# Recutting a pairwise-product kernel into passes of 128, 128, 256, 256, 256 rows

**Profile.** One profiled execution on the slowest core, in us unless ns is written; L12 is line 12 of the kernel. 1 busy time (PEld: TensorE's weight loads), 2 busy tenths in 40 slices (PEclk: granted clock), 3 DMA queues, 4 the chain that ended last, 5 costly groups with the idle time before them and its releaser, 6 DMA issues.

```text
span 427.9 us, 12416 instructions
## 1 busy us (share of the span) xinstructions
PE 402.8 (94%) x4612; PEld 280.7 (66%) x4612; DVE 307.5 (72%) x336; ACT 265.7 (62%) x1731; POOL 241.9 (57%) x260
## 2 busy tenths in 40 slices
PE   4588998969999999999999999999999999999997
PEld 3347888745767676767666767667667698974442
DVE  0125878666899999899999998899989878970000
ACT  1415689483597776575967765749587577761222
POOL 5777777777777777777777777777771000000000
PEclk9779999998999999999999999999999999999999
DMA  6897111123343333444333443333343200000000
GB/s 191 294 333 271 30 28 31 30 49 62 77 82 75 75 79 80 78 88 85 76 73 78 86 80 76 77 79 78 76 78 61 52 19 2 3 2 2 0 0 0
DMA packets 74110, 32.48 MB, mean 76 GB/s; under 512 B 59745, under 2 KB 67761, under 8 KB 74050
## 3 DMA queue, kind: packets, MB, share of 16 engines
q1 hardware_dynamic: 65314, 22.24, 20.7%
q0 software_dynamic: 8192, 8.40, 10.3%
q10 hardware_dynamic: 544, 1.05, 0.7%
HBM read 25.37 MB, written 6.30 MB: 74 GB/s over the span
## 4 chain that ended last, share of the span: by engine, by line
PE 69%; ACT 9%; issue 7%; DVE 7%; DMA 4%; POOL 3%; SPq 0%; DVEq 0%; ACTq 0%
PE t_ps L526 30%; PE acc L545 19%; PE t_ps L580 10%; PE t_ps L520 7%; ACT bprod L750 6%; DVE prod L658 5%; DMA gathered<-tbl_dram,idx 2%; ACT mixed L699 2%; POOL gathered L471 2%; PE tp L495 1%; PE tp L490 1%; DVE turned L680 1%; POOL xb L471 1%; DVE bprod L643 1%; ACT xt L699 1%
## 5 line engine op out<-in xcount | busy, mean ns | idle before, releaser
L658 DVE TENSOR_TENSOR prod<-t_ps,xt 128x1024 f32<-128x1024 f32 (+1 forms) x202 | 217.5, 1114 | 56.2 <-PE t_ps L526 51.3
L471 POOL DMA_INDIRECT gathered<-tbl_dram,idx x224 | 211.4, 944 | 68.3 <-issue 66.4
L526 PE MATMUL t_ps<-xt,kres 64*128 64x256 f32 (+1 forms) x2000 | 204.0, 347 | 11.3 <-ACT xt L699 4.6
L750 ACT ACTIVATE bprod<-bprod 128x64 f32<-128x64 f32 x768 | 183.9, 242 | 27.6 <-DVE bprod L643 25.0
L526 PEld LDWEIGHTS t_ps<-xt,kres 64*128 64x128 f32 x2000 | 159.2, 189 | 54.2 <-issue 22.8
L750 ACT ACTIVATION_READ_ACCUMULATOR bprod<-bprod 128x1 f32 x768 | 144.2, 188 | 0.0
L545 PE MATMUL acc<-prod,sel 128*32 128x256 f32 (+1 forms) x2000 | 99.3, 343 | 0.0
L545 PEld LDWEIGHTS acc<-prod,sel 128*32 128x32 f32 x2000 | 56.6, 110 | 36.6 <-issue 14.4
L643 DVE TENSOR_TENSOR bprod<-t_ps,xb 128x1024 f32<-128x1024 f32 x48 | 57.4, 1211 | 9.0 <-PE t_ps L520 5.2
L699 ACT ACTIVATE mixed<-xt 64x256 f32<-64x256 f32 (+2 forms) x140 | 55.2, 395 | 1.5
L520 PE MATMUL t_ps<-kres,xt 64*128 64x256 f32 x384 | 48.8, 383 | 0.7 <-ACT xt L699 0.5
(11 more groups left out here) (26 smaller groups left out, 56.1 us busy)
## 6 DMA issues: line engine op xcount, KB each, us to landing
kres<-kres_dram SPq DMA_DIRECT2D x9, 768.0 KB, 5.9
squares_dram<-turned SPq DMA_DIRECT2D x160, 32.0 KB
xt<-squares_dram SPq DMA_DIRECT2D x40, 128.0 KB
gathered<-tbl_dram,idx POOLq DMA_INDIRECT x224
squares_dram<-turned SPq DMA_DIRECT2D x64, 16.0 KB
xt<-squares_dram SPq DMA_DIRECT2D x16, 64.0 KB
pij<-w_pair_dram ACTq DMA_DIRECT2D x1, 512.0 KB, 4.2
pij<-w_dram ACTq DMA_DIRECT2D x1, 512.0 KB, 5.2
```

The lines of the kernel that those rows point to most:

```text
L471: pool.indirect_dma_start(out=block_tile(b)[:, t, DIM * half:DIM * (half + 1)], out_offset=None, in_=tables[f], in_offset=bass.IndirectOff ...
L526: mm = pe.matmul(t_ps[:, i % TBUFS, h, s * rows:(s + 1) * rows], kres[64 * h:64 * h + 64, (first + s) * P:(first + s + 1) * P], xt[64 * h: ...
L658: last = nc.vector.tensor_tensor(to[:, :, s:s + at, :], t[:, :, s:s + at, :], factors(i, s, at), ALU.mult)
L750: last = nc.scalar.activation(x, x, ACT.Copy, accum_out=b_sums[:, p % 2, t, row:row + 1])
```

**Starting point.**

| What | Value |
|---|---|
| Time, median of 3 runs | 429.95 us (429.74 to 430.0) |
| Time of the profiled execution | 429.69 us |
| Its span in the profile | 427.9 us |
| TensorE matmul busy | 402.8 us (94%) |
| VectorE busy | 307.5 us (72%) |
| ScalarE busy | 265.7 us (62%) |
| GpSimd busy | 241.9 us (57%) |
| Chain that ended last, by engine | PE 69%, ACT 9%, issue 7%, DVE 7%, DMA 4%, POOL 3% |

**Computes.**

```python
e = jnp.stack([tbl_0[ids[:, 0]], ..., tbl_31[ids[:, 31]]], axis=1)      # 1024 x 32 x 64
rows, cols = np.triu_indices(32, k=1)                                    # 496 pairs
p, q = e[:, rows, :], e[:, cols, :]
pij = jnp.einsum('bpe,dpe,bpd->bp', p, kernel, q)                        # kernel: 64 x 496 x 64
z = pij @ W.T + b                                                        # W: 256 x 496
h = jnp.concatenate([z, dense_ctx], axis=1)                              # dense_ctx: 1024 x 16
h = jnp.maximum(h @ W_top1 + b_top1, 0.0)                                # 272 x 512
h = jnp.maximum(h @ W_top2 + b_top2, 0.0)                                # 512 x 256
y = h @ W_top3                                                           # 256 x 1
```

**Change tried.** The passes become 128, 128, 256, 256, 256 rows. `xt` is laid out anew (512 columns per block, with the fourth pass after the second, and the fifth after the third). All blocks from the second pass on are turned by VectorE; TensorE turns those of the first pass alone. In passes of 256 rows, where a group of four B steps makes two B tiles, the second of them no longer follows the first, but comes after four other tiles. The model looks three tiles ahead instead of six for a turn that is due, and the places of the `mixed` copies and of the transfers into `xt` are adapted.

```diff
-PASS_ROWS = (128, 256, 256, 256, 128)
+PASS_ROWS = (128, 128, 256, 256, 256)
...
-XT_AT = (0, 128, 384, 0, 256)
-XT_AFTER = (None, None, None, 1, 1)
-XT_ROWS = 640
+XT_AT = (0, 128, 256, 0, 256)
+XT_AFTER = (None, None, None, 1, 2)
+XT_ROWS = 512
...
-MACROS = [(p, s, HALF // PASS_ROWS[p]) for p in range(NPASS) for s in range(0, NSTEPS, HALF // PASS_ROWS[p])]
+B_APART = 4
+
+
+def macros():
+    out = []
+    for p in range(NPASS):
+        k = HALF // PASS_ROWS[p]
+        held = []
+        for s in range(0, NSTEPS, k):
+            if k == 2 and STEPS[s][0] == "B" and STEPS[s - 1][0] == "B" and not held:
+                held = [(p, s, k)] + [None] * B_APART
+                continue
+            out.append((p, s, k))
+            if held:
+                held.pop()
+                if len(held) == 1:
+                    out += held
+                    held = []
+        assert not held
+    return out
+
+
+MACROS = macros()
...
-TURNED = BLOCKS + 8
+TURNED = BLOCKS
...
     for i in range(NM):
-        ahead = needs(min(i + 6, NM - 1))
+        ahead = needs(min(i + TBUFS, NM - 1))
...
-    at = max(first - (4 if p else 1), PLACE[p * BLOCKS + 4 * w + 3], MIX_USES[n - 2][3] + 1 if n > 1 else 0)
+    at = max(first - (4 if p else 1), min(first, PLACE[p * BLOCKS + 4 * w + 3]), MIX_USES[n - 2][3] + 1 if n > 1 else 0, max(MIX_AT, default=0))
...
             for b in range(TURNED, NB):
                 move_out(b)
-                behind = int(tiles_in(b) == 1)
-                if b - behind >= TURNED and tiles_in(b - behind) == tiles_in(b):
-                    move_in(b - behind)
+                if tiles_in(b) > 1:
+                    move_in(b)
+                else:
+                    if b > TURNED and tiles_in(b - 1) == 1:
+                        move_in(b - 1)
+                    if b == NB - 1 or tiles_in(b + 1) > 1:
+                        move_in(b)
                 if b % BLOCKS == 0 and b // BLOCKS >= 2:
                     load_dense(b // BLOCKS - 2)
-            move_in(NB - 1)
```

**Forecast.** TensorE was taken to set the time from 40 us on. From 430 us, 6 us for the hole at the change of passes and 2 us for spread B tiles gave 422 us, 8 times in 10 between 417.5 and 427.5.

**Effect.** The edit cost 2.4% of the run time.

The changed kernel takes 440.19 us (median of 4 runs, 439.6 to 441.57) beside 429.88 us for the kernel before (also four runs by now): a ratio of 1.0245, 95% interval 1.0217 to 1.0272. It is slower by 10.3 us. The profiled execution took 441.57 us, its span is 439.7 us.

A forecast was written before the change was run, and what follows sets the result against it.

The forecast's parts named there:

- the hole is a matter of supply: Change from first to second pass: TensorE waits for gathers, then turning through DRAM; earlier gathering gives back 6 us.
- The first eight blocks of the second pass: Second pass: these blocks leave TensorE's transposes and ScalarE's copies; counted within the 6 us expected back.
- The B tiles apart: 256-row passes: spreading single B tiles evens VectorE's and ScalarE's load, ending 3.8 us of VectorE idling; about 2 us gained.
- The turns on VectorE: Mostly first pass: 64 turns instead of 56 cost VectorE about 3 us, where it has time to spare.
- The rival of the forecast: Second and third passes: SyncE's queue delays blocks, turns stall VectorE; costs 9 us more than the 6 saved, 433 us; slower 0.10.

**Why the prediction was wrong.**

The prediction was 422 us (417.5 to 427.5), faster with a chance of 0.86; the kernel takes 440.19 us, 2.45% more than before.

**The main cause.** TensorE waits 17.5 us for blocks that had long been gathered but were not yet in `xt`; before, it was 1.8 us. Two things on the way from the gather to `xt` make them late: the places of the turns in VectorE's fixed order, and behind them SyncE's queue, which a block of two tiles holds for 4.3 to 5.3 us, while its gathers take 5.0. The first is shown. With nothing changed but the places of the turns, 5 us earlier throughout, the ratio to the kernel before fell from 1.0245 to 1.0126; with 10 us from the third pass on the kernel took 431.75 us, a ratio of 1.0103, and the waits were 7.8 us. So the places are worth about half of the loss, or somewhat more. The second is read from the traces. With a look-ahead of six tiles the turns of blocks 3 to 8 of the third pass came 4 to 12 us sooner, blocks 4 to 7 left SyncE's queue within 1 us of the same moments, since the blocks ahead of them were turned as late as before, and the kernel took 438.93 us, not told apart from 440.19. Late blocks also feed on each other: one of the third pass had landed at about 129.9 us and was turned at 149.0, behind a product that came late because TensorE had waited 3.95 us for an earlier block.

**The step that failed: the hole is a matter of supply, it closes when the second pass is gathered before it is needed, and 6 us come back.** The gathers were indeed early: they ran at the same 1.25 us a call, and VectorE never waited for one before a turn. But the forecast took a gathered block for a usable one. In the second pass and up to the ninth block of the third lie some 6 to 19 us between landing and turn, and then 6.8 us for the way through DRAM where SyncE's queue is free, 12 us for the ninth block of the second pass, where it is not. With the gathers of the third pass starting 8 us sooner and the order kept, the kernel took 441.6 us, no faster. The cause given for the old hole was only in part right, too: of the 6.0 us that TensorE waited in 60 to 100 us before, 1.8 were for a transfer and 1.7 for a product of VectorE, which itself stood 4.2 us behind a gather; 2.5 were for ScalarE's copies. Those 6 us did go, but 4.9 us of new waits came in their place. At the end of the second pass the changed kernel was 3.4 us ahead.

**The first eight blocks of the second pass, which leave TensorE and ScalarE.** This was counted as pure gain; the longer way of these blocks was put at nothing in the sum. TensorE's turning had put two blocks into place with 0.66 us of transposes and one copy of 0.6 us; the way through DRAM took 12 us for the ninth block of the same pass, with its wait for SyncE's queue. With those eight blocks turned by TensorE again the kernel took 436.0 us, a ratio of 1.0144 instead of 1.0245.

**Only the first change of passes was looked at.** The forecast found the hole at the second pass and asked whether it closes. In the kernel before, the third pass had its first product at 168.1 us, 44 us after its first gather at 123.75; after the change it has it at 123.2 us, 39 us after its first gather at 83.76. The hole thus moved there and grew: 12.6 of the 17.5 us are waited between 120 and 157 us, and the 31 tiles from there cost 18.9 us more than before. The kernel's own model would have told: in `event_places` the first twelve tiles of the third pass take 28.5 us of model time after the change and 17.0 us before it.

**The B tiles apart.** This step held: VectorE's 3.8 us of waits for ScalarE's sums vanished, and with the tiles back together they returned (3.9 us) and the kernel took 443.56 us, so the spacing is worth 3.4 us where 2 were forecast. **The turns on VectorE** also cost what was said: its busy time rose from 307.5 to 310.8 us, 3.3 us against a forecast of 3.

**The rival of the forecast** named 433 us: blocks queue up on SyncE, and TensorE waits at new blocks of the second and third passes. The waits came in both passes, and the queue had its part in both. Its price was misread for the second pass: the 0.6 to 0.7 us of issue stand for transfers of a block of two tiles, while those of one tile took 0.43 us, and a block 2.4 to 3.6 us of the queue in all. In the third pass its wait for its own transfer out counts as well. The late turns in VectorE's order, whose moving alone gave back about half of the loss, were not in it. The turns did not stall VectorE in the first pass either: it waited for no gather ahead of them. The size was missed too: 15.7 us more of waits for transfers instead of some 9.

What stays open is the last 1%: with the turns moved up 7.8 us of waits remained, while blocks stood 4 to 7 us in front of SyncE's queue. Fewer gathers at the same places of the turns did not shorten it (434.3 us). That the queue is all of it was not shown, since the one run that relieved it, with the transfers in issued by ScalarE, stalled ScalarE by 27 us and took 451.7 us. Nor was a kernel run in which every block is turned as soon as it lands, so how much of the hole is supply after all is not known.

**What to carry to other kernels.**

When a change moves work onto a route with more hops, price the whole way from "data landed" to "data usable", the place of each hop in its engine's fixed order included; here VectorE was never seen waiting for a gather before a turn, and that was the sign that the turns stood too late. Then look at what stands behind the step: moving turns up by 4 to 12 us won nothing where the next queue was full. A static order computed from a model is only as good as the model's clock: compare a few of its times with the trace after every change of stages. And when a hole at one stage boundary is closed, look at the next boundary, because its slack has changed as well.

**What the runs showed of the hardware.**

In the third pass of the changed kernel a transfer of 32 KB out to DRAM took 2.0 to 2.4 us from issue to landing and one of 128 KB in 2.0 to 3.1 us; in the second pass one of 64 KB in took 3.50 us. On SyncE a two-tile block holds the queue for 4.3 to 5.3 us, 2.5 us to issue four transfers out and most of the rest in waiting for them. Handing the issue of one transfer a block to ScalarE was not free: its waits for the transfers out came to 27.4 us in 150 us. The granted clock stood at its lower level, 0.50 or 1.2 GHz, for the 6.6 us from 140.3 us on, from the end of a wait of TensorE of 3.95 us, and came to 0.84 on average where TensorE was busy 27.25 of 40 us; in the next 40 us it was back at 0.99.
